# Keys stored and placed by token halves, and an attention start and an MLP start in a new order

**Profile.** The page is one execution under the profiler, slowest core; times in us unless marked ns, Lnnn a source line. Parts: engine busy times, 40 slices in busy tenths (PEclk is TensorE's granted clock), DMA queues, the critical chain, the costliest instruction groups (busy, mean ns, idle before and its releaser), DMA issues.

```text
span 407.4 us, 5439 instructions; the slowest of 8 cores (400.0 to 407.4 us)
## 1 busy us (share of the span) xinstructions
PE 301.8 (74%) x1758; PEld 256.3 (63%) x1758; DVE 295.3 (72%) x653; ACT 221.4 (54%) x400; POOL 139.3 (34%) x302
## 2 busy tenths in 40 slices
PE   3500004589999888597968688975689989999996
PEld 1200004448887777476757566964579989999995
DVE  0799999738689999578844789565488865866654
ACT  2689996452746654464667255471057856455420
POOL 4377771432501354124212512566015021323300
PEclk9955555669999999899998699998589998999999
DMA  6799500171499999749975644369402076461001
GB/s 142 260 347 270 194 1 0 58 230 49 180 246 325 314 294 327 248 130 300 318 246 172 177 129 182 80 142 191 84 22 47 2 227 239 162 244 62 0 2 51
DMA packets 18796, 68.17 MB, mean 167 GB/s; under 512 B 3930, under 2 KB 4762, under 8 KB 15130
## 3 DMA queue, kind: packets, MB, share of 16 engines
q1 hardware_dynamic: 16224, 51.41, 41.3%
q0 software_dynamic: 2352, 15.37, 12.2%
q10 hardware_dynamic: 192, 1.05, 1.3%
HBM read 52.32 MB, written 10.75 MB: 155 GB/s over the span
## 4 chain that ended last, share of the span: by engine, by line
PE 51%; DVE 20%; DMA 15%; issue 5%; ACT 5%; POOL 2%; SPq 0%; ACTq 0%; POOLq 0%; DVEq 0%
PE bank L644 17%; DVE gr_junk L565 8%; PE bank L674 8%; DMA outputs_by_expert<-bl_out 4%; PE bank L965 3%; PE bank L2090 3%; PE bank L1969 3%; DMA at_w<-in_query_rows 3%; DMA unit_raw<-in_moe_w,ro_weights_at 3%; DMA at_raw<-in_WkT 3%; PE bank L1012 2%; DVE unit_lo L281 2%; PE bank L2048 2%; DMA at_raw<-in_Wv 2%; PE bank L442 2%
## 5 line engine op out<-in xcount | busy, mean ns | idle before, releaser
L281 DVE TENSOR_TENSOR unit_lo<-unit_raw,unit_hi 128x1024 fp32r<-128x1024 f32 x65 | 91.1, 1439 | 9.9 <-ACT unit_hi L272 4.8
L272 ACT ACTIVATE unit_hi<-unit_raw 128x1024 fp32r<-128x1024 f32 x50 | 50.1, 1055 | 6.1 <-DMA unit_raw<-in_moe_w,ro_weights_at 6.1
L281 POOL TENSOR_TENSOR unit_lo<-unit_raw,unit_hi 128x1024 fp32r<-128x1024 f32 x10 | 25.0, 2503 | 59.8 <-ACT unit_hi L272 59.7
L451 PE MATMUL bank<-ident,gr_sim 128*128 128x128 f32 x32 | 6.6, 400 | 50.2 <-DVE gr_sim L587 50.2
L451 PEld LDWEIGHTS bank<-ident,gr_sim 128*128 128x128 f32 x32 | 6.4, 312 | 51.0 <-issue 51.0
L478 ACT ACTIVATE gr_junk<-gr_sim,gr_mid 128x512 bf16<-128x512 f32 x48 | 34.6, 723 | 3.9 <-POOL gr_mid L520 0.9
L644 PE MATMUL bank<-ml_xT_hi,unit_hi 128*128 128x256 f32 x128 | 36.5, 285 | 0.0
L644 PE MATMUL bank<-ml_xT_hi,unit_lo 128*128 128x256 f32 x128 | 36.2, 283 | 0.0
L644 PE MATMUL bank<-ml_xT_lo,unit_hi 128*128 128x256 f32 x128 | 36.2, 283 | 0.0
L1031 POOL CAST unit_hi<-unit_raw 128x1024 fp32r<-128x1024 f32 x13 | 15.8, 1218 | 58.8 <-PE bank L1012 36.6
L1012 PE MATMUL bank<-unit_hi,bl_hT_hi 128*128 128x512 f32 x30 | 14.3, 478 | 17.4 <-DVE bl_hT_lo L999 17.4
(11 more groups left out here) (348 smaller groups left out, 961.3 us busy)
## 6 DMA issues: line engine op xcount, KB each, us to landing
unit_raw<-in_moe_w SPq DMA_DIRECT2D x10, 1536.0 KB, 12.6
unit_raw<-in_mlp_w SPq DMA_DIRECT2D x8, 1536.0 KB, 8.2
rows_by_expert<-bl_kept SPq DMA_DIRECT2D x1, 3840.0 KB, 28.9
bl_kept<-rows_by_expert SPq DMA_DIRECT2D x15, 256.0 KB, 8.2
outputs_by_expert<-bl_out SPq DMA_DIRECT2D x15, 256.0 KB, 5.5
at_K<-h_hi SPq DMA_DIRECT2D x8, 256.0 KB, 9.5
x<-in_x SPq DMA_DIRECT2D x4, 256.0 KB, 5.4
at_raw<-in_WqT SPq DMA_DIRECT2D x1, 1024.0 KB, 12.7
```

The costliest lines, as they stand in the source:

```text
L272: act.activation(g["w_hi"][buffer_of(u)][:, part], raw[:, part], ACT.Copy).then_inc(ready, 1)
L281: return eng.tensor_tensor(g["w_lo"][buffer_of(u)][:, part], g["raw"][raw_of(u)][:, part], g["w_hi"][buffer_of(u)][:, part].bitcast(F32), ...
L451: last = pe.matmul(bank[:, t, q * P:(q + 1) * P], S[:, q, t * P:(t + 1) * P], ident[:], start=True, stop=True)
```

**Old kernel.**

| what | before |
|---|---|
| time, median of 3 runs (lowest to highest) | 411.58 us (409.77 to 411.79) |
| the profiled execution's own time | 409.13 us |
| span of its slowest core | 407.4 us |
| spans of the 8 cores | 400.0 to 407.4 us |
| busy share TensorE, VectorE, ScalarE, GpSimd | 74%, 72%, 54%, 34% |
| mean granted TensorE clock | 0.873 |
| low part of a third of a unit's weights on VectorE (L281) | x65, 1439 ns each |
| a maximum over a head's scores (L2267) | x32, 549 ns each |

**Reference program.**

```python
x = x + tanh(g_xattn[0]) * graph(ctx, layernorm(x))          # stage 1
x = x + tanh(g_ffn[0])   * mixture_of_experts(layernorm(x))  # stage 2
x = x + tanh(g_xattn[1]) * similarity_softmax(layernorm(x))  # stage 3
x = x + tanh(g_ffn[1])   * block(layernorm(x))               # stage 4, below

def block(h0):                        # D = 512, 16 heads of 32, F = 2048, R = 16
    x = rmsnorm(h0, ln1_w)
    q, k, v = x @ Wq.T, x @ Wk.T, x @ Wv.T
    p = softmax(causal(q @ k.T / sqrt(32)))
    attn = (p @ v) @ Wo.T
    mod = 0.1 * tanh(attn @ A)        # A: 512 x 16
    h = rmsnorm(h0, ln2_w)
    gate = silu(h @ W_in.T + mod * (h @ A) @ B)
    return h0 + (gate * (h @ W_up.T)) @ W_down.T
```

**Change tried.**

- **Keys.** The parts of the keys are stored with the own tokens (k = 0) in columns 0 to 255 and the others in 256 to 511, so each copy out of PSUM is contiguous, and a key tile kt lies at `key_column(kt)`. K is placed in 24 transfers of half the tokens instead of 12 of all of them: SyncE issues 16 for the two copies of the high part, GpSimd 4 for the low part of the first half, ScalarE 4 for that of the second, two of them behind the high parts of the values.
- **Scores.** The key operand of a score reads two blocks out of the two halves; the mask goes to another block of columns.
- **Rows.** `query_rows` and then `key_rows` (now four transfers, one for each key tile) are issued by GpSimd ahead of the weights that it splits, the residual's scale ahead of both.
- **Constants.** Constants and the clearing of the value operand are made by GpSimd in the stage before the attention.
- **The MLP's first units.** The split of unit 0's weights moves: ScalarE's high parts behind the high parts of the values, VectorE's low parts of up and down into score steps 1 and 2; unit 1's low gate part goes from GpSimd to VectorE. Half of unit 0's first up product is computed in the attention's last steps, and the first products, the turning of the modulation and its addition to the gate are interleaved. The rows of the modulation are written by two operations instead of three, its high part directly in place without a copy.

```diff
@@ -623,37 +623,54 @@
         self.y_ps = before.y_ps.after(per_tile) if before else Signal(sem(tag + "_y_done"))
         self.acc_r = before.acc_r.after(per_tile) if before else Signal(sem(tag + "_y_added"))
 
+    def products(self, pe, u, q, which, k, chunks=range(DC)):
+
+        g, n, p = self.g, self.tokens, buffer_of(self.items[u])
+        more = self.mod is not None and which == 0
+        to = g["bank"][:, 2 * (q % 2) + which, k * n:(k + 1) * n]
+        for d in chunks:
+            at = (which * DC + d) * UH + (q % self.groups + k) * P
+            for m, (w, a) in enumerate(((g["w_hi"], self.xT_hi), (g["w_hi"], self.xT_lo), (g["w_lo"], self.xT_hi))):
+                last = pe.matmul(to, w[p][:, at:at + P], a[:, d, :], start=d + m == 0 and (k == 0 or not more),
+                                 stop=d == DC - 1 and m == 2 and not more)
+        return last
+
+    def modulate(self, pe, u, q):
+
+        b_stack, m_stack = self.mod
+        n = self.tokens
+        for k in range(self.chunks):
+            at = u * UH + (q % self.groups + k) * P
+            last = pe.matmul(self.g["bank"][:, 2 * (q % 2), k * n:(k + 1) * n], b_stack[:, at:at + P], m_stack[:],
+                             start=False, stop=k == self.chunks - 1)
+        self.g_ps.mark(last)
+
+    def gate_ready(self, pe, u, q):
+        pe.wait_ge(self.g["gate_l"], self.items[u] + 1)
+        self.sil_r.wait(pe, q - 1)
+
+    def up_ready(self, pe, u, q):
+        pe.wait_ge(self.g["up_l"], self.items[u] + 1)
+        self.hid_r.wait(pe, q - 1)
+
+    def up_group(self, pe, u, q):
+        self.up_ready(pe, u, q)
+        for k in range(self.chunks):
+            last = self.products(pe, u, q, 1, k)
+        self.u_ps.mark(last)
+
     def gate_up_group(self, pe, u, q, between=None):
 
...
-            (self.g_ps, self.u_ps)[which].mark(last)
-            if between is not None and which == 0:
-                between()
+        self.gate_ready(pe, u, q)
+        for k in range(self.chunks):
+            last = self.products(pe, u, q, 0, k)
+        if self.mod is not None:
+            self.modulate(pe, u, q)
+        else:
+            self.g_ps.mark(last)
+        if between is not None:
+            between()
+        self.up_group(pe, u, q)
 
...
         root(1)
+        g["at_constants"](pool, step)
         norm(0)
         norm(1)
         root(2)
         root(3)
+        g["at_clear"](pool, step)
         norm(2)
         norm(3)
...
 
...
@@ -1803,8 +1824,12 @@
     def tokens(a, k):
         return a.rearrange("p (s k n) -> p s k n", s=SLOTS, n=P)[:, :, k, :]
 
-    def keys_bank(o):
-        return bank[:, QK_BANKS[o], 0:NO].rearrange("p (s n) -> p s n", n=P)
+    def half(k):
+        return slice(k * NO, (k + 1) * NO)
+
+    def key_column(kt):
+        return kt % 2 * NO + kt // 2 * P
+
     turned = [bank[:, 2 + 2 * p:4 + 2 * p, :].rearrange("p b n -> p (b n)")[:, 0:SW] for p in range(2)]
 
     def with_keys(flat, kt):
+
+    def place_keys(eng, k, part, j, c):
+        place(eng, K[:, :, half(c)], k, part[:, :, half(c)], j, rows_in if (k, c) == (2, 0) else k_in[j])
 
     def sync(sp):
 
@@ -1871,10 +1899,12 @@
         sp.wait_ge(q_l, GB)
         for j in range(GH):
             place_queries(j)
-        sp.wait_ge(k_h, 2 * GB)
-        for j in range(GH):
-            for k in range(2):
-                place(sp, K, k, k_hi, j, k_in[j])
+        for j in range(0, GH, 2):
+            for c in range(2):
+                sp.wait_ge(k_h, (c + 1) * GB)
+                for head in (j, j + 1):
+                    for k in range(2):
+                        place_keys(sp, k, k_hi, head, c)
         sp.wait_ge(q_in, 48 * GH)
         sp.dma_start(ml["b_raw"][:], i["B"].rearrange("r (c n) -> (r c) n", n=F_ * RK // P)).then_inc(ml["b_in"], 16)
         place_max(0)
...
         step(pool.memset(ml["m_rows"][:], 0.0))
         pool.tensor_copy(ident_r, ident[:]).then_inc(cst, 1)
 
+    g["at_clear"], g["at_constants"] = clear_values, constants
+
     def gpsimd(pool):
         step = linked(pool, g["pool_chain"])
...
-        pool.wait_ge(q_p, GB)
-        pool.dma_start(Q[KQ:KQ + SLOTS].rearrange("p e n -> p (e n)"), i["query_rows"].bitcast(F32R)).then_inc(rows_in, 16)
 
         r_sc, r_bi = g["r_sc"], g["r_bi"]
         step(pool.tensor_scalar(r_sc[:], g["mv"][:, :, 1], LN_EPS, None, ALU.add))
@@ -1950,6 +1965,24 @@
         for t in OWN:
             last = pool.tensor_scalar(x[:, t, :], x[:, t, :], r_sc[:, t:t + 1], r_bi[:, t:t + 1], ALU.mult, ALU.add)
         last.then_inc(ml["residual"], 1)
+        pool.wait_ge(q_p, GB)
+        pool.dma_start(Q[KQ:KQ + SLOTS].rearrange("p e n -> p (e n)"), i["query_rows"].bitcast(F32R)).then_inc(rows_in, 16)
+        pool.wait_ge(att.wqk_l, QK_PARTS)
+        pool.wait_ge(att.wu_p, 2)
+        of_tokens = i["key_rows"].bitcast(F32R).rearrange("p (e s k n) -> p e s k n", s=SLOTS, k=2, n=P)
+        for kt in range(T):
+            to = K[KQ:KQ + SLOTS + 2, :, key_column(kt):key_column(kt) + P]
+            pool.dma_start(to, of_tokens[:, :, kt // 2, kt % 2, :]).then_inc(rows_in, 16)
+
+        pool.wait_ge(k_l, GB)
+        for j in range(GH):
+            place_keys(pool, 2, k_lo, j, 0)
+
+        att.value_weights_lo(pool)
+        pool.wait_ge(ml["a_h"], 1)
+        pool.tensor_tensor(ml["A_split"][:, :, 1, :], att.A[:], ml["A_split"][:, :, 0, :].bitcast(F32), ALU.subtract)\
+            .then_inc(ml["a_l"], 1)
+        gate_lo(pool, g, MLP_FIRST)
 
         pool.wait_ge(u_p, T)
         pool.memset(ml["b_stack"][:].bitcast(F32), 0.0).then_inc(ml["residual"], 1)
@@ -2032,10 +2065,10 @@
 
         def scores(e):
             if e % GB == 0:
-                pe.wait_ge(k_in[e // GB], 48)
+                pe.wait_ge(k_in[e // GB], 80)
             if e == 0:
                 pe.wait_ge(q_in, 48 * GH)
-                pe.wait_ge(rows_in, 32)
+                pe.wait_ge(rows_in, 80 + 16 * GH)
                 pe.wait_ge(cst, 1)
             if e == 1:
 
@@ -2045,9 +2078,9 @@
                 to = bank[:, score_bank(e, slot), 0:keys]
 
                 at_least(pe, mx_r, SLOTS * head_before(e) + slot + 1)
-                pe.matmul(to, Q[0:KQ + SLOTS, e, slot * P:(slot + 1) * P], K[0:KQ + SLOTS, e, 0:keys], start=True,
-                          stop=False)
-                own = to[:, keys - 2 * P:keys - P]
+                seen = K[0:KQ + SLOTS, e, :].rearrange("p (k s n) -> p k s n", k=2, n=P)[:, :, 0:slot + 1, :]
+                pe.matmul(to, Q[0:KQ + SLOTS, e, slot * P:(slot + 1) * P], seen, start=True, stop=False)
+                own = to[:, slot * P:(slot + 1) * P]
                 last = pe.matmul(own, ident_r, mask[0], start=False, stop=True)
                 last.then_inc(s_p, 1)
 
@@ -2072,7 +2105,7 @@
             at_least(pe, ex_r, e - 1)
             for kt in range(T):
                 rhs = Q[0:KQ + SLOTS + 2, e, (0 if kt < 2 else P):NO]
-                pe.matmul(with_keys(turned[e % 2], kt), K[0:KQ + SLOTS + 2, e, kt * P:(kt + 1) * P], rhs,
+                pe.matmul(with_keys(turned[e % 2], kt), K[0:KQ + SLOTS + 2, e, key_column(kt):key_column(kt) + P], rhs,
                           start=kt < 2, stop=kt == 1)
 
             own = turned[e % 2][:, 0:4 * P].rearrange("p (b n) -> p b n", b=2)[:, :, 0:P]
@@ -2117,6 +2150,10 @@
                 turn_out(due(s, LAG + TURN, GB))
             if due(s, LAG + PRODUCT) is not None:
                 product(due(s, LAG + PRODUCT))
+            if s == UP_AHEAD:
+                pe.wait_ge(mx_r, SLOTS * HEADS)
+                g["ml_units"].up_ready(pe, 0, 0)
+                g["ml_units"].products(pe, 0, 0, 1, 0)
 
     def scalar(act):
         def queries_hi(o):
@@ -2125,7 +2162,7 @@
 
         def keys_hi(k, o):
             act.wait_ge(k_p, k * GB + o + 1)
-            act.activation(tokens(k_hi[:, o, :], k), keys_bank(o), ACT.Copy).then_inc(k_h, 1)
+            act.activation(k_hi[:, o, half(k)], bank[:, QK_BANKS[o], 0:NO], ACT.Copy).then_inc(k_h, 1)
 
         queries_hi(0)
         tile["exponential"](act, 3)
@@ -2151,13 +2188,11 @@
             last.then_inc(ml["xt_h"], 1)
         for o in range(GB):
             keys_hi(1, o)
-        gate_up_hi(act, g, MLP_FIRST)
-        down_hi(act, g, MLP_FIRST)
+        act.wait_ge(k_l, 2 * GB)
+        for j in range(2):
+            place_keys(act, 2, k_lo, j, 1)
         act.wait_ge(ml["hat_p"], 1)
         act.activation(haT[:], bank[0:2 * RK, 5, 0:NO], ACT.Copy).then_inc(ml["hat_r"], 1)
-        act.wait_ge(k_l, 2 * GB)
-        for j in range(GH):
-            place(act, K, 2, k_lo, j, k_in[j])
         act.wait_ge(v_0, 1)
 
         def values_hi(kt):
@@ -2169,6 +2204,10 @@
 
         for kt in range(3):
             values_hi(kt)
+        for j in range(2, GH):
+            place_keys(act, 2, k_lo, j, 1)
+        gate_up_hi(act, g, MLP_FIRST)
+        down_hi(act, g, MLP_FIRST)
 
         def max_hi(n):
             act.wait_ge(mt_p, n + 1)
...
@@ -2237,8 +2276,6 @@
```

(55 more changed lines are left out.)

**Effect.** Run time went down by 2.7%.

The kernel after the change took 401.96 us (median of 4 runs), against 411.0 us for the kernel before beside it. Undisturbed executions took 399.53, 400.48 and 400.63 us; against those of before the ratio is 0.9731 (95% interval 0.9695 to 0.9768), so the change is 2.7% or about 11 us faster. The prediction of 404.5 us, 399 to 410, holds it.

What follows compares the result with a forecast made beforehand. The prediction took the attention kernel, where the change acts, to be bound by placing operands, not arithmetic. Its terms, 6.5 - 2.9 + 2 + 1.5 = 7 us gained, led to 404.5 us, range 399 to 410.

Steps and rivals of the forecast that it cites:

- The first score at 283 instead of 289.2 us, 6 to 7 us gained: Before the first score: earlier query rows, key rows and first key half cut 6 to 7 us from TensorE's 8.9 us wait.
- pieces of 1 KB move bytes no faster: Key transfers into K: cut into 1 KB pieces, the bytes move no faster than before; no size of its own.
- The 2.8 us wait ahead of the values stays: TensorE before the values: the 2.8 us wait remains, since GpSimd issues nine transfers ahead of the weights it splits.
- VectorE's two splits cost 2.9 us: First score steps: two splits of the first MLP unit, 1.44 us each, move there from idle time, minus 2.9 us.
- full clock gives 2 back: First score steps: a TensorE that has not gone to half clock gives about 2 us back.
- The MLP's beginning, 1 to 2 us: MLP's start: the product brought ahead fills an idle 0.7 us and the new order keeps TensorE fed, worth 1 to 2 us.
- The sum: Whole change: 6.5 - 2.9 + 2 + 1.5 = 7 us gained.
- The other side, 414 us through late half transfers: First score: slow 1 KB pieces and late GpSimd issues keep it at 289 us, splits add 2.9; slower had chance 0.10.

**Why the prediction was right, and where it was not.**

**Main cause, foreseen in part.** TensorE waited 8.9 us ahead of the first score for 32 KB of query rows that GpSimd issued last, behind constants and the splitting of weights, into DMA engines full of keys. The prediction named this wait and the earlier issue of the rows as its cure; it did not see that moving the constants alone would have cured it as well. The kernel before with nothing but the two row transfers issued earlier needs 148.9 us from the first projection to its end, against 157.6 before and 149.2 with the whole change; with nothing but the constants made a stage earlier it needs 150.1 us. With either one alone the first score no longer waits for the rows: with the rows moved it follows the values at once, and with the constants moved it waits for keys that land about 1 us after the rows. With the constants already early, moving the rows back behind the weights leaves the time as it was (149.0 us): the rows are then last again, but at 32 to 34 us, when the change's keys land too. The 24 half transfers, which give the change its name, are not the cause: with keys placed whole again and all else as changed, the first score comes 3.6 us earlier still.

**The first score at 283 instead of 289.2 us, 6 to 7 us gained: right.** It came 6.4 us earlier, counted from the first projection (39.2 to 32.8 us). The forecast laid the remaining wait on the second half of the keys, and the trace shows just that: 4.8 us for a key transfer. It also said that pieces of 1 KB move bytes no faster; a 128 KB transfer landed in 9.6 us where one of 256 KB had taken 9.5. By the trace's semaphore events the keys of the first four heads were complete 27.6 us after the first projection in the kernel before and 33.1 us after it in the change, on the slowest cores. The halves alone don't explain that: with the rows issued behind them, they were complete at 27.0 to 30.3 us. "DMA: Bandwidth & Descriptors" of the Trainium skill, section "Issuing engines are not separate DMA queues", says that transfers of all issuing engines run on the same 16 DMA engines and interleave. The traces agree: GpSimd's 32 KB took 11.7 us among the keys, 3.9 us in the change, and 2.5 us in the kernel with nothing but the rows moved, where they were issued ahead of all keys too.

**The 2.8 us wait ahead of the values stays: wrong.** The prediction set GpSimd's nine transfers against it and left out the 5 us of constants that went away. The split of the weights began 19.8 us after the first projection instead of 21.7, and TensorE waited 1.0 us, for A's low part. It changed no sum, since the values ended at 27.2 us and the keys landed at about 33.

**VectorE's two splits cost 2.9 us, full clock gives 2 back: wrong in both terms.** The first score steps took 10.7 us before and 10.7 after, and 10.8 with the splits put back to their old place. TensorE was at half clock for most of them in all three (mean granted clock 0.62 to 0.64), and that bounds them; VectorE had 1.7 of 5 us idle without the splits. The change did not take away the half clock, it only ended the wait sooner: only where no wait was left, with the rows moved alone and no splits in them, did these steps take 8.7 us. As far as the runs show, the splits are free only beside the slow clock. With whole keys and the splits in these steps, one core was granted 0.84 and still took 10.4 us. Its window there (length, busy PE, PEld, DVE, ACT, POOL, clock, DMA share, GB/s) shows VectorE busy throughout, and TensorE with idle time at nearly full clock:

```profile
275.00:280.00 5.00, 3.83 (x26) 3.28 (x25) 5.00 (x11) 0.72 (x3) 1.13 (x1) 0.96 0.74 163
```

So the two terms were two limits of nearly the same height, either of which holds the steps at about 10.5 us, and not a cost and a gain to add up. A split in a score step also measured 1.22 us, not the page's mean of 1.44. That the sum was off by only 0.9 us here is luck: the 2.9 and the 2 nearly cancel.

**The MLP's beginning, 1 to 2 us: right.** With the old beginning put back alone it costs 1.6 us in the median (150.8 against 149.2 us). Most of it lies ahead of the MLP's first product, which is the one brought into TensorE's last gaps in the attention (33.8 against 32.1 us). A spell at half clock at the MLP's start, on 6 of 8 cores before and on none after, is worth less: in the old order the MLP took 73.0 us on cores without it and mostly 73.5 to 73.7 with it, in the new order 73.4.

**The sum.** It was 7 us; measured from the first projection it is 8.4, the terms being 6.4, nothing and about 2. The kernel's time fell by about 11 us in all, and 9.6 us between the two profiled executions; of these, 8.3 us lie behind the first projection of the slowest core and 1.3 ahead of it. The median core reached the first projection 4.4 us earlier (240.8 against 245.2 us). That difference arises in the stage of the experts, whose code is unchanged (its last product ended at 211.7 instead of 215.6 us on the median core); four further kernels with the same code up to the attention as after the change reached it at 243.1 to 245.8 us. So what the kernel gained beyond 8.4 us is not shown to come from the change.

**The other side, 414 us through late half transfers: did not occur,** although half of it was real. The halves do land the first heads' keys late, but 33 us after the first projection, not at the rows' 39.

**What to carry to other kernels.**

When the first use of an operand waits for several transfers, find which lands last; here a 32 KB transfer that a busy engine issued last held up the first heads, whose keys had been there for 11 us. Before large transfers are cut into halves to land sooner, see whether the small ones come last, and compare for each order when all of the first consumer's own bytes are complete. A wait taken off TensorE is worth its length only if the clock's next fall doesn't land on busier work, so count both on every core.

**What the runs showed of the hardware.**

Where the half clock falls moves by core: with whole keys and the same program, cores needed between 145.2 and 148.8 us from the first projection to the end, the slower ones with 1.2 GHz for 13.6 us or more after the first scores had begun, the faster ones for 6.8. In the first score steps of that kernel, where VectorE also has its splits, the time did not follow the clock (10.4 us at a mean granted clock of 0.84, 12.0 at 0.74, 10.2 at 0.67, 10.6 at 0.57). In the steps with turned scores, from the first one to the MLP's first product, a spell cost 2.2 to 3.7 us.

In the kernel before, VectorE's two splits of unit 0 ran beside GpSimd's own splits and took 2.9 us each; in the change, with GpSimd idle, the same operation took 1.2 us. Their lines in the two timelines, before and after:

```profile
271.65 2.35 POOL L1446 TENSOR_TENSOR at_wu_lo<-at_wu,at_wu_hi 128x1024 fp32r<-128x1024 f32 x1
...
272.57 5.82 DVE L281 TENSOR_TENSOR unit_lo<-unit_raw,unit_hi 128x1024 fp32r<-128x1024 f32 x2 [1.46 <-ACT unit_hi L272]
...
274.61 2.70 POOL L281 TENSOR_TENSOR unit_lo<-unit_raw,unit_hi 128x1024 fp32r<-128x1024 f32 x1
```

```profile
284.82 1.22 DVE L281 TENSOR_TENSOR unit_lo<-unit_raw,unit_hi 128x1024 fp32r<-128x1024 f32 x1
...
286.89 1.22 DVE L281 TENSOR_TENSOR unit_lo<-unit_raw,unit_hi 128x1024 fp32r<-128x1024 f32 x1
```

With the splits put back to their old place in the changed kernel, both cases stand next to each other: VectorE's first split ran mostly beside GpSimd's and took 2.6 us, the second followed behind it and took 1.2 us (3.77 us in all on core 1):

```profile
261.85 2.38 POOL L281 TENSOR_TENSOR unit_lo<-unit_raw,unit_hi 128x1024 fp32r<-128x1024 f32 x1 [2.60 <-ACT unit_hi L272]
...
262.68 3.77 DVE L281 TENSOR_TENSOR unit_lo<-unit_raw,unit_hi 128x1024 fp32r<-128x1024 f32 x2 [3.48 <-ACT unit_hi L272]
```

"SBUF — State Buffer" of the Trainium skill, section "Who interferes with whom", says that a VectorE instruction with two SBUF inputs contends with a GpSimd instruction that reads SBUF. The traces agree: 2.6 to 2.9 us beside GpSimd's splits, 1.2 us without.
